# Windowed attention on one core: another order of the side jobs of a step on three engines

**Trace summary.** One profiled execution on the slowest core, in us unless ns is written; L12 is line 12 of the kernel. 1 busy time (PEld: TensorE's weight loads), 2 busy tenths in 40 slices (PEclk: granted clock), 3 DMA queues, 4 the chain that ended last, 5 costly groups with the idle time before them and its releaser, 6 DMA issues. The chain is left out here.

```text
span 5193.4 us, 136697 instructions
## 1 busy us (share of the span) xinstructions
PE 4847.4 (93%) x38519; PEld 3622.6 (70%) x38519; DVE 3936.1 (76%) x9088; ACT 3769.2 (73%) x8417; POOL 3416.4 (66%) x6649
## 2 busy tenths in 40 slices
PE   4999999999999999999999999996999999999998
PEld 3677677777677777777777777674777777777776
DVE  4666667766667667676677666675899999999999
ACT  2777777777777777777777677775778788777887
POOL 5455555555555555564565555554899989989998
PEclk9999999999999999999999999998999999999999
DMA  2666676666676676666666666666112112112112
GB/s 75 159 167 160 155 171 157 162 168 153 160 168 160 163 169 162 161 159 161 163 158 163 164 157 157 167 161 177 50 67 68 67 67 72 67 67 69 66 67 68
DMA packets 343448, 681.83 MB, mean 131 GB/s; under 512 B 70188, under 2 KB 109352, under 8 KB 342632
## 3 DMA queue, kind: packets, MB, share of 16 engines
q1 hardware_dynamic: 334832, 670.38, 50.9%
q10 hardware_dynamic: 7800, 2.01, 0.2%
HBM read 174.66 MB, written 108.53 MB: 55 GB/s over the span
## 5 line engine op out<-in xcount | busy, mean ns | idle before, releaser
L684 DVE TENSOR_REDUCE neg_max<-ps_s 128x4 f32<-128x1024 f32 x975 | 1189.6, 1220 | 550.2 <-PE ps_s L385 542.8
L530 ACT ACTIVATE prob<-ps_t 128x1024 f32<-128x1024 f32 x972 | 995.1, 1024 | 491.3 <-PE ps_t L401 485.4
L422 PE MATMUL ps_o<-prob,v_sb 128*32 128x256 f32 x7776 | 1027.9, 385 | 15.9 <-ACT prob L530 15.8
L1291 ACT ACTIVATE scaled<-ps_y,gate 128x128 f32<-128x128 f32 x3072 | 887.0, 388 | 114.6 <-PE ps_y L1233 101.5
L1408 DVE SCALAR_TENSOR_TENSOR part<-ps_y,gate,part 128x128 f32<-128x128 f32 x2304 | 790.1, 343 | 35.7
L401 PE MATMUL ps_t<-st 97*128 97x256 f32 x3888 | 664.5, 293 | 42.7 <-DMA st<-max_rows 42.5
L385 PE MATMUL ps_s<-st 96*128 96x256 f32 x3900 | 663.8, 293 | 30.0 <-DVE neg_max L684 21.1
L422 PE MATMUL ps_r<-prob,ones 128*32 128x256 f32 x5184 | 685.3, 385 | 0.0
L401 PEld LDWEIGHTS ps_t<-st 97*128 97x128 f32 x3888 | 546.1, 190 | 177.5 <-DMA st<-max_rows 82.6
L666 DVE SCALAR_TENSOR_TENSOR nat<-ps_w,qk_bias,nat 128x512 fp32r<-128x512 f32 x492 | 366.6, 745 | 371.3 <-ACT nat L569 371.3
L1233 PE MATMUL ps_y<-e_hi,t_hi 128*128 128x512 f32 x1536 | 555.3, 443 | 90.0 <-DVE part L1408 61.6
(11 more groups left out here) (174 smaller groups left out, 11544.0 us busy)
## 6 DMA issues: line engine op xcount, KB each, us to landing
st<-nat SPq DMA_DIRECT2D x1312, 192.0 KB, 4.0
st<-nat SPq DMA_DIRECT2D x1312, 96.0 KB, 3.3
t_in<-mixed SPq DMA_DIRECT2D x105, 512.0 KB, 3.7
out_dram<-t_out SPq DMA_DIRECT2D x192, 256.0 KB, 2.2
y<-in_x_dram SPq DMA_DIRECT2D x152, 256.0 KB, 2.8
acc<-in_x_dram SPq DMA_DIRECT2D x148, 256.0 KB, 3.1
mixed<-acc SPq DMA_DIRECT2D x111, 256.0 KB, 2.6
mixed<-acc SPq DMA_DIRECT2D x185, 128.0 KB, 2.4
```

The lines of the kernel that those rows point to most:

```text
L422: mm = pe.matmul(bank[first:first + HD, cols], left, prob[:, h, half * SEQ:(half + 1) * SEQ], start=(half == 0), stop=(half == 1), tile_po ...
L530: act.activation(prob[:, 2 * pair:2 * pair + 2, :].rearrange("p h s -> p (h s)"), ps_t[:], ACT.Exp, scale=SCALE).then_inc(exp_done, 1)
L684: dve.tensor_reduce(neg_max[:, k % 2, 4 * pair:4 * pair + 4], ps_s[:].rearrange("p (a t) -> p a t", a=4), AX.X, ALU.max, negate=True).then ...
L1291: last = act.activation(scaled[:, p, slot % 2, e - ON_DVE, :], ps_y[y][1][:, (e - ON_DVE) * D:(e - ON_DVE + 1) * D], ACT.Copy, scale=gate[ ...
```

**Starting point.**

| what | before |
|---|---|
| time, median of 3 runs | 5185.71 us (5179.82 to 5201.26) |
| profiled execution, its own time | 5195.2 us |
| its span in the trace | 5193.4 us |
| PE busy, whole span | 4847.4 us (93%) |
| DVE / ACT / POOL busy, whole span | 3936.1 / 3769.2 / 3416.4 us |
| PE busy from 200 to 3500 us | 3183.8 of 3300 us |
| DVE / ACT / POOL busy from 200 to 3500 us | 2289.3 / 2372.8 / 1849.4 us |
| granted TensorE clock, mean | 0.988 |

**Reference program.**

```python
x = x + _L0_conv_ref(_ln_c(x), Wq, Wk, Wv, ln_gamma, ln_beta)
# in _L0_conv_ref, for each of 4 * 81 windows of 256 pixels:
lx = (lx - mu) * jax.lax.rsqrt(var + EPS) * ln_gamma + ln_beta
q = jnp.einsum('bsc,qc->bsq', lx, Wq)
k = jnp.einsum('bsc,qc->bsq', lx, Wk)
v = jnp.einsum('bsc,vc->bsv', lx, Wv)
attn = jnp.einsum('bhsd,bhtd->bhst', q, k) * scale
attn = jax.nn.softmax(attn, axis=-1)
out = jnp.einsum('bhst,bhtd->bhsd', attn, v)
```

**Change tried.** The order of work within a step changes on TensorE, ScalarE and VectorE, and the table of side jobs with it. In odd steps the projection qk2 stands behind the first transposed scores. In even steps the projection qk1 stands ahead of the second weighing, and turn0 ahead of the turning of the maxima, so that the second and third weighing stand together. No operation is added or taken away.

```diff
--- before.py
+++ after.py
@@ -61,13 +61,18 @@
 
 def jobs_beside(k):
 
-    out = [(f"qk{c}", pair_beside(k, c)) for c in (0, 2) if pair_beside(k, c) is not None]
+    out = []
+    if pair_beside(k, 0) is not None:
+        out.append(("qk0", pair_beside(k, 0)))
+    if pair_beside(k, 2) is not None:
+        out.append(("qk2", pair_beside(k, 2)))
     if k + 1 >= 0:
         out.append(("v", k + 1))
     out += [(f"back{part}", group) for group in groups_beside(k, BACK_AT) for part in range(2)]
+    out += [("turn0", group) for group in groups_beside(k, TURN_AT)]
     if pair_beside(k, 1) is not None:
         out.append(("qk1", pair_beside(k, 1)))
-    out += [(f"turn{half}", group) for group in groups_beside(k, TURN_AT) for half in range(2)]
+    out += [("turn1", group) for group in groups_beside(k, TURN_AT)]
     return out
 
 
@@ -474,15 +479,17 @@
                 def window(turn, k):
 
                     scores(turn, k + 1, 0)
-                    for c in (0, 2):
-                        if pair_beside(k, c) is not None:
-                            project(turn, pair_beside(k, c), c)
+                    if pair_beside(k, 0) is not None:
+                        project(turn, pair_beside(k, 0), 0)
                     if k >= 0:
                         scores_t(turn, k, 0)
+                    if pair_beside(k, 2) is not None:
+                        project(turn, pair_beside(k, 2), 2)
                     scores(turn, k + 1, 1)
                     if k + 1 >= 0:
-                        for half in range(2):
-                            project_v(turn, k + 1, half)
+                        project_v(turn, k + 1, 0)
+                    if k + 1 >= 0:
+                        project_v(turn, k + 1, 1)
                     if k >= 0:
                         scores_t(turn, k, 1)
                     scores(turn, k + 1, 2)
@@ -493,14 +500,14 @@
                             turn_back(turn, group, part)
                     if k >= 0:
                         scores_t(turn, k, 2)
+                    for group in groups_beside(k, TURN_AT):
+                        turn_rows(turn, group, 0)
                     if k + 1 >= 0:
                         max_turn(turn, k + 1)
+                    if pair_beside(k, 1) is not None:
+                        project(turn, pair_beside(k, 1), 1)
                     if k >= 0:
                         weigh(turn, k, 1)
-                    if pair_beside(k, 1) is not None:
-                        project(turn, pair_beside(k, 1), 1)
-                    for group in groups_beside(k, TURN_AT):
-                        turn_rows(turn, group, 0)
                     if k >= 0:
                         weigh(turn, k, 2)
                     for group in groups_beside(k, TURN_AT):
@@ -595,31 +602,32 @@
 
                     if k >= 0:
                         exponentials(turn, k, 0)
-                    for c in (0, 2):
-                        if pair_beside(k, c) is not None:
-                            qk_upper(turn, pair_beside(k, c), c)
+                    if pair_beside(k, 2) is not None:
+                        qk_upper(turn, pair_beside(k, 2), 2)
+                    if pair_beside(k, 0) is not None:
+                        qk_upper(turn, pair_beside(k, 0), 0)
                     if k >= 0:
                         exponentials(turn, k, 1)
-                    for group in groups_beside(k, NORM_AT):
-                        normalise(turn, group, 0)
                     for group in groups_beside(k, BACK_AT):
                         for part in range(2):
                             z_upper(turn, group, part)
+                    for group in groups_beside(k, NORM_AT):
+                        normalise(turn, group, 0)
                     if k >= 0:
                         exponentials(turn, k, 2)
                     if k + 1 >= 0:
                         copy_max(turn, k + 1)
                         max_row(turn, k + 1)
+                    for group in groups_beside(k, TURN_AT):
+                        copy_pixels(turn, group, 0)
                     if pair_beside(k, 1) is not None:
                         qk_upper(turn, pair_beside(k, 1), 1)
                     if k >= 0:
                         logarithms(turn, k)
                     for group in groups_beside(k, TURN_AT):
-                        copy_pixels(turn, group, 0)
+                        copy_pixels(turn, group, 1)
                     if k >= 0:
                         reciprocals(turn, k)
-                    for group in groups_beside(k, TURN_AT):
-                        copy_pixels(turn, group, 1)
                     for group in groups_beside(k, NORM_AT):
                         normalise(turn, group, 1)
 
@@ -699,19 +707,20 @@
                     maxima(turn, k + 1, 1)
                     if k + 1 >= 0:
                         values(turn, k + 1)
-                    for c in (0, 2):
-                        if pair_beside(k, c) is not None:
-                            qk_lower(turn, pair_beside(k, c), c)
+                    if pair_beside(k, 2) is not None:
+                        qk_lower(turn, pair_beside(k, 2), 2)
+                    if pair_beside(k, 0) is not None:
+                        qk_lower(turn, pair_beside(k, 0), 0)
                     maxima(turn, k + 1, 2)
                     for group in groups_beside(k, BACK_AT):
                         for part in range(2):
                             z_lower(turn, group, part)
                     for group in groups_beside(k, STATS_AT):
                         row_statistics(turn, group)
+                    for group in groups_beside(k, PIX_AT):
+                        pixel_statistics(turn, group)
                     if pair_beside(k, 1) is not None:
                         qk_lower(turn, pair_beside(k, 1), 1)
-                    for group in groups_beside(k, PIX_AT):
-                        pixel_statistics(turn, group)
 
                 for k in range(FIRST, 0):
                     window(0, k)
```

**Outcome.** The kernel now needs 0.57% more time.

| | median | runs | ratio to before, 95% interval |
|---|---|---|---|
| before | 5194.66 us | 5179.82 to 5202.76, 6 runs | 1 |
| after | 5219.48 us | 5208.75 to 5235.80, 6 runs | 1.0057 (1.0038 to 1.0076) |

A forecast was written before the change was run, and what follows sets the result against it. TensorE was taken to set the time, busy 3184 of 3300 us in order, so added waits cost their full length unless later ones shrink. Terms 50 + 18 + 22 - 22 - 8 = +60 us gave 5246 us, range 5190 to 5295.

The forecast's parts named there:

- Slower: Whole kernel: the change makes it slower, by 60 us to 5246 us; chance 0.73, against 0.12 for faster.
- within 0.5%: Whole kernel: the time after the change stays within 0.5% of before; chance 0.15.
- The wait for the row of maxima in odd steps: First transposed scores in odd steps: they lose the projection's cover; some 54 steps at 0.4 us, 22 us added.
- The same wait in even steps: First transposed scores after odd steps: 70 waits, 40.1 us already there; the sum adds nothing for them.
- The buffer that comes free only with za_lo: Reused ps_w bank behind two turn-backs: row turn waits 72 times, 50 us; 36 more steps, every second time projection, 18 us.
- The waits that go: Even steps: second half of turned rows loses its 22.4 us wait, the projection part of 9.6 us; counted as 22 and 8.

**Why the prediction was right in its direction and more than twice too high.**

What sets the outcome: in odd steps the change puts the projection of q and k behind the first transposed scores, and with that takes away the work that covered the landing of the row of maxima. The changed kernel with this projection alone put back took 5165.1 us against 5219.5 us, 54 us less and even 26 us less than the kernel before (ratio 0.9959); the waits for the maxima in odd steps were 43 us with the move and 3 us without. Each of these waits costs about 0.24 us beyond its named length, as the odd steps that wait are that much longer than the others when the wait is taken off; with 56 more waits an estimate of 13 us, which beside 41 us of named waits accounts for the 54. In the kernel before, the move alone cost 34 us (ratio 1.0069). Moving the even steps' projection instead, where the row is sent 0.9 us ahead of the step's first scores (2.2 us in odd steps, medians), cost 191 us, and putting the values' projection in the odd one's place left 3 us of such waits and took 5161.4 us, 31 us less than before: it is the cover that counts.

Point by point:

- Slower: right. The kernel is slower by 25 us, 5219.5 us, within the range of 5190 to 5295 us; 60 us were forecast. The 25 us are 0.57%, with an interval from 0.38 to 0.76%, so that "within 0.5%", given a chance of 0.15, is not excluded.
- The wait for the row of maxima in odd steps, put at 22 us: the mechanism was right, the size was not. The forecast counted 54 odd steps at 0.4 us, those with neither a row turn nor a turn-back in the step before, on the ground that a row turn in the step before gives the row time to land. These 54 waited 24 us, as forecast. But the 36 after a row turn alone waited 12 us too, the 36 after a turn-back alone 5 us and the 35 after both 2 us, 43 us in all. And the waits were taken at their named length: moving the projection cost 54 us of time. This term was the mis-sized one.
- The same wait in even steps was put at nothing more than before. It rose from 41 to 58 us, and stayed at 57 us with the odd projection put back; so it belongs to the other parts of the change.
- The buffer that comes free only with za_lo, put at 68 us: as waits, right. The row turn waited 47.5 us and the projection 17.5 us. As a loss, wrong: with these waits in it and the odd projection put back, the kernel was 26 us faster than before, where the forecast's terms without the 22 us for the odd steps give a loss of 38 us. The sum did not look at what the same moves save.
- The waits that go, 22 us at the second row turn and 8 us at the projection: they went, 22.4 and 9.6 us. A third went that was not forecast: the second scores waited 20.7 us for VectorE's maxima before and 1.3 us after.
- What the sum left out, and where it went wrong most: the second and third weighing stand together. A weighing uses the array in pieces of 32 columns, and joining two of them takes out two changes to or from a wider matmul, worth about 0.3 us in a step. From the turning of the maxima to the next step's scores an even step without a turn takes 3.26 us instead of 3.57, and the whole step is busy 10.01 us instead of 10.42. In odd steps the row turn used to part the weighings as well: those with a row turn alone and no wait take 9.21 us instead of 9.49. The kernel before with its weighings joined and the row turn behind them took 5169.4 us (ratio 0.9965), with 16 us more of waits than before. In the change without its odd projection, 35 us more of waits and 26 us less time leave about 60 us that TensorE saved; the steps of its trace give 62 us, 41 in the even and 21 in the odd ones.

So the measured 25 us are about 54 for the uncovered landing less 26 to 29 for the rest, in which about 60 us of saved TensorE time and some 50 us of old waits outweigh 65 us of new ones and smaller ones beside them. The forecast took the wrong part for the main one: it put 68 us on the shared buffer, which did not decide, and 22 us on the landing, which did, and left out the gain of the joined weighings. That it came out on the right side was in part luck: one term too small and one gain left out stood against one term that cost next to nothing. What stays open is what the row turn's wait for za_lo costs by itself: a kernel with it and one without it, both with the odd projection in its old place, took 5165.1 and 5169.4 us.

**What to carry to other kernels.**

Ahead of a wait for a DMA, work of an engine that is not needed at once is cover: before moving it, compare the time from the DMA's issue to its landing (3.5 us here at the median of the waits of odd steps, up to 4.8) with what still stands between. Where matmuls of different shapes of the array alternate, count the changes: here two changes cost 0.3 us with no wait in the profile. And a list of waits is half of a balance: set it against the length of whole steps, kind by kind, before taking a new wait for a loss, or its named length for its price.

**What the hardware showed that was not expected.**

A long wait of TensorE can cost more than its length. In the kernel with the even steps' projection moved, one wait for the row of maxima lasted 3.40 us, and the matmuls behind it were slow:

```profile
2066.79 0.72 PE L385 MATMUL ps_s<-st 96*128 96x256 f32 x4
2070.91 1.22 PE L401 MATMUL ps_t<-st 97*128 97x256 f32 x4 [3.40 <-DMA st<-max_rows]
2071.93 0.63 PE L442 MATMUL ps_w<-za_hi,wqk_hi 128*128 128x512 f32 x1
2072.36 0.63 PE L442 MATMUL ps_w<-za_lo,wqk_hi 128*128 128x512 f32 x1
```

Two stretches of 5 us of the same kernel: busy time of each engine (PE first), granted clock, share of DMA and GB/s:

```profile
2065.00:2070.00 5.00, 2.51 (x30) 1.52 (x26) 2.21 (x3) 4.00 (x10) 0.25 (x1) 0.97 0.95 225
2070.00:2075.00 5.00, 4.09 (x14) 3.61 (x15) 0.00 (x0) 1.75 (x3) 1.74 (x2) 0.50 0.96 199
```

While TensorE stood still the DMA engines were busy to 0.95, and the row landed late; then the granted clock fell to 0.50, that is 1.2 GHz instead of 2.4, and a matmul of the projection followed the last after 0.43 us instead of 0.23. The Trainium skill, TensorE: Matmul & The Clock Gate, "Part 1: The HAM clock gate (the "warmup" mystery)", tells that the clock is throttled unless activity releases it; the trace agrees. Over the stretches of 5 us between 130 and 3530 us the clock that was not granted adds up to 87 us in this kernel (65 stretches under 0.97), against 14 us before (9 stretches) and 20 us after (16). Its waits for the maxima grew by some 150 us and its time by 191 us. Of the 41 us between, about 18 us are an estimate for 76 more waits in even steps at the 0.24 us that a wait costs beyond its length; the 73 us more of missing clock, of which a part falls into the waits themselves, are the likely rest, which no run separates. In the changed kernel the 6 us more than before are a small part.
